# Index preparation by layout and round by round, in one block, in a kernel of lookups and 13 LSTMs

### Which function is being tuned?

```python
FM = [0, 0, 1, 1, 2, 2, 3, 3, 4, 5, 5]
def step(carry, xt):
    h, c = carry
    g = xt @ Wx + h @ Wh + b
    i, f, gg, o = jnp.split(g, 4, axis=-1)
    c = jax.nn.sigmoid(f) * c + jax.nn.sigmoid(i) * jnp.tanh(gg)
    h = jax.nn.sigmoid(o) * jnp.tanh(c)
    return ((h, c), None)
...
m_from = lstm_last(base_emb[from_seq], seq_Wx, seq_Wh, seq_b)
m_to = lstm_last(base_emb[to_seq], seq_Wx, seq_Wh, seq_b)
def enc(ne, fe, Wx, Wh, b, nums, fr):
    x = jnp.concatenate([ne[nums], fe[fr]], axis=-1)
    return lstm_last(x, Wx, Wh, b)
nwf = jax.vmap(enc)(nwf_num_emb[fm], nwf_freq_emb[fm], nwf_Wx[fm], nwf_Wh[fm], nwf_b[fm], nwf_numbers, nwf_freqs)
...
feats = jnp.concatenate([goby_emb[goby_idx], bool_emb[is_indel], bool_emb[matches_ref], m_from, m_to,
                         count_emb[count_fwd], count_emb[count_rev], nwf], axis=-1)
return jax.nn.relu(feats @ reduce_W + reduce_b)
```

### Which lines change?

The host code lays the indices out in the order in which the lookups use them, so that no turning is needed: 352 indices a partition and round, digits made by five elementwise operations on VectorE and stored with two transfers. Rounds 0 and 1 are made ahead of the loop, round 2 in cell 2, each later round in the small cell of an earlier round. Tables and weights come replicated from the host in eight transfers that ScalarE issues. There is one block instead of two, so no wait of all engines between. To fit beside the loop's buffers, `ig` and `tanh_c` have one buffer instead of two, with waits to match. The small gathers are spread: 8 before the loop and 1 a cell, where 36 stood before and 4 a cell followed. The block-diagonal weights are made by GpSimd in two operations instead of by VectorE in four.

```diff
+FIRST_ROUNDS = 2
+ROUND_AT = {(2 if _r == 2 else NUMBER["nwf", _r - 3, 1]): _r for _r in range(FIRST_ROUNDS, NWF_T)}
...
-            def _(sp):
-                for n, src in enumerate((goby_idx, is_indel, matches_ref, count_fwd, count_rev)):
-                    sp.dma_start(few_in[:, n, :], src.rearrange("(b s) -> b s", s=SLOTS)).then_inc(s_few, 16)
-                for k, src in enumerate((from_seq, to_seq)):
-                    sp.dma_start(seq_in[k][:, :], src.rearrange("(b s) t -> b (s t)", s=SLOTS)).then_inc(s_in[k], 16)
-                sp.dma_start(cst[:, :], consts).then_inc(s_cst, 16)
-                for k, src in enumerate((numbers, freqs)):
-                    sp.dma_start(nwf_in[k][:, :].rearrange("p (j c) -> p j c", j=FEATURES),
-                                 src.rearrange("j (b s) t -> b j (s t)", s=SLOTS)).then_inc(s_in[2 + k], 16)
-                for n in range(2):
-                    store_pass(sp, n)
...
-                sp.wait_ge(s_zero, 1)
-                for dst, src in table_dmas:
-                    sp.dma_start(dst, src).then_inc(s_tables, 16)
-                for dst, src in weight_dmas:
-                    sp.dma_start(dst, src).then_inc(s_weights, 16)
-                store_pass(sp, 2)
-                store_pass(sp, 3)
-                for dst, src in row_dmas:
-                    sp.dma_start(dst, src, allow_slow_non_contiguous=True).then_inc(s_rows, 16)
-                store_pass(sp, 4)
-                store_pass(sp, 5)
-                for n in range(2):
-                    sp.wait_ge(s_stored[n], 16 * stores_before(len(PASSES) + n))
-                sp.wait_ge(s_rows, 16 * len(row_dmas))
-
...
-            @block.tensor
-            def _(pe):
-                for n in range(len(PASSES)):
-                    pe.wait_ge(s_digits, n + 1)
-                    for grp in range(GROUPS[n]):
-                        at = groups_before[n] + grp
-                        if at >= 4:
-                            pe.wait_ge(s_evicted, at - 3)
-                        for q in range(4):
-                            block_at = (4 * grp + q) * P
-                            last = nc.tensor.transpose(tp[at % 4][:, q, :], dig[n % 2][:, block_at:block_at + P],
-                                                       ident_bf[:, :])
-                        last.then_inc(s_turned, 1)
-
...
-        ig = sb("ig", [P, 2, 2 * CH], F32, work)
-        tanh_c = sb("tanh_c", [P, 2, 2 * CH], F32, work)
+        EARLY = 8
+        LATE = 1
...
+        ig = sb("ig", [P, 2 * CH], F32)
+        tanh_c = sb("tanh_c", [P, 2 * CH], F32)
+
+        raw = sb("raw", [P, 2, SHARE], I32)
+        near = sb("near", [P, SHARE], I16)
+        wrap = sb("wrap", [P, SHARE], I16)
+        low_of = sb("low_of", [P, 2, SHARE], BF16)
+        high_of = sb("high_of", [P, 2, SHARE], U8)
+
...
+        def in_range(dve, near, wrap, src, rows, to=None):
+            link(dve, nc.vector.tensor_scalar(near, src, float(-rows), float(rows - 1), ALU.max, ALU.min))
+            link(dve, nc.vector.tensor_scalar(wrap, near, 0.0, float(rows), ALU.is_lt, ALU.mult))
+            return nc.vector.tensor_tensor(near if to is None else to, near, wrap, ALU.add)
+
+        def make_few(dve):
+            dve.wait_ge(s_few, 16)
+            for a, b, rows in ((0, 1, 100), (1, 3, 2), (3, 5, 12500)):
+                link(dve, in_range(dve, few_f[:, a:b, :], few_idx[:, a:b, :], few_in[:, a:b, :], rows))
+            nc.vector.tensor_copy(few_idx[:, :, :], few_f).then_inc(s_few_idx, 1)
+
+        def make_tokens(dve):
+            dve.wait_ge(s_tokens, 16)
+            in_range(dve, tok_near, tok_wrap, tok_raw, VOCAB, tok_of).then_inc(tokens_made, 1)
+
+        def load_raw(sp, r):
+            at_least(sp, digits_made, r - 1)
+            sp.dma_start(raw[:, r % 2, :], indices[:, r, :]).then_inc(raw_here[r % 2], 16)
+
+        def make_digits(dve, r):
+            dve.wait_ge(raw_here[r % 2], 16 * (r // 2 + 1))
+            link(dve, in_range(dve, near[:, :], wrap[:, :], raw[:, r % 2, :], NWF_ROWS))
+            at_least(dve, digits_stored[r % 2], 32 * (r // 2))
+            nc.vector.tensor_scalar(low_of[:, r % 2, :].bitcast(I16), near[:, :], 127, LOW_BITS,
+                                    ALU.bitwise_and, ALU.bitwise_or)
+            link(dve, nc.vector.tensor_scalar(wrap[:, :], near[:, :], 7, 7, ALU.logical_shift_right, ALU.bitwise_and))
+            nc.vector.tensor_copy(high_of[:, r % 2, :], wrap[:, :]).then_inc(digits_made, 1)
+
+        def store_digits(sp, r):
+            sp.wait_ge(digits_made, r + 1)
+            for to, of in ((low_dram, low_of), (high_dram, high_of)):
+                sp.dma_start(to[r, :, :, :, :].rearrange("j g u c -> (j g u c)").rearrange("(p c) -> p c", p=P),
+                             of[:, r % 2, :]).then_inc(digits_stored[r % 2], 16)
+
...
             ab_is_done(pool, ("gate", n, 1))
-            at_least(pool, c_ready, n - 1)
-            nc.gpsimd.tensor_tensor(ig[:, n % 2, cols], gates[0][:, n % 2, cols], gates[1][:, n % 2, cols],
+            at_least(pool, c_ready, n)
+            nc.gpsimd.tensor_tensor(ig[:, cols], gates[0][:, n % 2, cols], gates[1][:, n % 2, cols],
...
-            at_least(act, h_ready, n - 1)
-            at_h(tanh_c[:, n % 2, in_sbuf(n)], c_of(n), [(0, 0, wp, None), (1, wp, wq, None)],
+            at_least(act, h_ready, n)
+            at_h(tanh_c[:, in_sbuf(n)], c_of(n), [(0, 0, wp, None), (1, wp, wq, None)],
                  ACT.Tanh).then_inc(tanh_ready, 1)
...
+                sp.dma_start(few_in, few).then_inc(s_few, 16)
+                sp.dma_start(tok_raw, tokens).then_inc(s_tokens, 16)
+                for r in range(FIRST_ROUNDS):
+                    load_raw(sp, r)
+                sp.wait_ge(tokens_made, 1)
+                sp.dma_start(tok_dram.rearrange("t (k h) z o l -> (t k) (h z o l)", k=2), tok_of
+                             ).then_inc(tokens_stored, 16)
+                store_digits(sp, 0)
                 for s in range(2):
                     load_tokens(sp, s)
-                for p in range(LOW_RING):
+                load_pair(sp, 0)
+                store_digits(sp, 1)
+                for p in range(1, LOW_RING):
                     load_pair(sp, p)
-                for dst, src in late_dmas:
-                    sp.dma_start(dst, src).then_inc(s_late, 16)
+                for r in range(FIRST_ROUNDS, FIRST_ROUNDS + 2):
+                    load_raw(sp, r)
                 for s in range(2, 2 + AHEAD):
                     load_tokens(sp, s)
                 for n in range(NCELLS):
@@ -788,6 +664,10 @@
                     s = later_seq(n)
...
+                    if n - 1 in ROUND_AT:
+                        store_digits(sp, ROUND_AT[n - 1])
+                        if ROUND_AT[n - 1] + 2 < NWF_T:
+                            load_raw(sp, ROUND_AT[n - 1] + 2)
...
+                nc.vector.memset(seq_tab[:, :], 0.0)
+                make_few(dve)
+                make_tokens(dve)
+                make_digits(dve, 0)
+                make_x_weights(dve)
+                make_tables(dve)
+                make_digits(dve, 1)
...
-                    if n < 4:
-                        place_nwf_w(dve, *divmod(n, 2))
...
+                    if n in ROUND_AT:
+                        make_digits(dve, ROUND_AT[n])
...
+                pool.wait_ge(s_cst, 16)
+                pool.wait_ge(s_rows, 16)
+                for z in range(2):
+                    place_nwf_w(pool, z)
+                pool.wait_ge(s_small_set, 2)
+                pool.wait_ge(s_few_idx, 1)
+                gather_small(pool, SMALL[:EARLY])
...
+                for dst, src, there in ((cst[:, :], consts, s_cst), (xb_f, seq_x_w, s_x_w),
+                                        (tab_f, tables, s_tables), (seq_wh[:, :, :], seq_h_w, s_h_w),
+                                        (nwf_rows[:, :, :, :], rows, s_rows), (nwf_bias[:, :, :], bias, s_bias),
+                                        (rest_w[:, :], rest_rows, s_late), (seq_out_w[:, :], seq_rows, s_late)):
+                    act.dma_start(dst, src).then_inc(there, 16)
...
+    kinds = [f[k].reshape(FEATURES, LANES, 4, 4, NWF_T) for k in ("r_nwf_numbers", "r_nwf_freqs")]
+    stream = np.empty((NWF_T, NPAIRS, 4, 2, CH), np.int32)
+    for j, pair in enumerate(PAIRS):
+        for u, (ty, m, quads) in enumerate(pair):
+            first, count = SETS[m]
+            unit = kinds[ty][first:first + count, :, quads[0]:quads[-1] + 1]
+            stream[:, j, :, u, :] = unit.transpose(4, 3, 2, 0, 1).reshape(NWF_T, 4, CH)
+    indices = stream.reshape(NWF_T, P, SHARE).transpose(1, 0, 2)
```

More of the change, by code:

```diff
@@ L64 @@
 SET_LAST = [max(j for j, pair in enumerate(PAIRS) if pair[0][1] == m) for m in range(NSETS)]
[L67 to L77, removed]
+SHARE = 2 * FEATURES * B // P
 PAIRS_AT = [[] for _ in CELLS]
@@ L136, in at_least, with build @@
         eng.wait_ge(sem, value)
```

(162 more changed lines are left out.)

126 lines of the change are left out of this document (25 added, 101 removed).

### What does the profiler show before the change?

The page is one execution under the profiler, slowest core; times in us unless marked ns, Lnnn a source line. Parts: engine busy times, 40 slices in busy tenths (PEclk is TensorE's granted clock), DMA queues, the critical chain, the costliest instruction groups (busy, mean ns, idle before and its releaser), DMA issues.

```text
span 1869.1 us, 59759 instructions
## 1 busy us (share of the span) xinstructions
PE 1699.5 (91%) x25092; PEld 780.9 (42%) x25092; DVE 1423.0 (76%) x1279; ACT 1488.3 (80%) x2579; POOL 929.2 (50%) x476
## 2 busy tenths in 40 slices
PE   2157989999999999999999999999999999999995
PEld 2112434444444444444444444444444444444444
DVE  7056668888888788888888888887888888888871
ACT  3235768888888888888888888888888888898883
POOL 7435874445444444545444544545444544545442
PEclk9578999999999999999999999999999999999997
DMA  6696778888888888888888898888888888888831
GB/s 171 103 311 207 233 228 287 283 267 282 276 289 267 279 281 287 275 272 280 284 276 276 277 285 279 283 275 278 284 274 270 288 279 283 276 276 280 283 133 46
DMA packets 166154, 484.24 MB, mean 259 GB/s; under 512 B 53213, under 2 KB 104959, under 8 KB 120831
## 3 DMA queue, kind: packets, MB, share of 16 engines
q1 hardware_dynamic: 163327, 480.27, 78.1%
q0 software_dynamic: 2560, 0.15, 1.2%
HBM read 474.04 MB, written 6.09 MB: 257 GB/s over the span
## 4 chain that ended last, share of the span: by engine, by line
PE 73%; ACT 12%; issue 5%; POOL 1%; DMA 1%; DVE 1%; SPq 0%; DVEq 0%; POOLq 0%
PE ab L648 31%; PE e_ps L571 19%; PE f_ps L648 11%; ACT gate L688 9%; PE ab L598 8%; PE ab L535 3%; ACT tanh_c L688 1%; ACT f_ps L697 1%; ACT gate L697 1%; DMA last_h<-nwf_h 0%; PE e_ps L924 0%; POOL ig L718 0%; POOL small_rows L281 0%; DVE kept L583 0%; DMA low<-last_h 0%
## 5 line engine op out<-in xcount | busy, mean ns | idle before, releaser
L718 POOL TENSOR_TENSOR ig<-gate 128x1024 f32<-128x1024 f32 x192 | 410.8, 2140 | 842.6 <-ACT seq_x L542 568.3
L561 DVE TENSOR_SCALAR hot<-low,cst 128x4096 bf16<-128x4096 bf16 x352 | 451.4, 1283 | 170.4 <-PE e_ps L571 166.3
L571 PE MATMUL e_ps<-hot,tab 128*32 128x512 bf16 x8448 | 529.7, 385 | 26.4 <-DVE kept L583 26.2
L583 DVE SCALAR_TENSOR_TENSOR kept<-high,cst,e_ps 128x1024 f32<-128x1024 uint8 x352 | 449.1, 1276 | 28.8 <-PE e_ps L571 20.0
L648 PE MATMUL ab<-seq_h,seq_wh 64*64 64x512 f32 x3072 | 409.3, 592 | 0.0
L571 PEld LDWEIGHTS e_ps<-hot,tab 128*32 128x32 bf16 x8448 | 204.8, 97 | 409.3 <-issue 251.1
L745 POOL TENSOR_TENSOR seq_h<-gate,tanh_c 128x1024 f32<-128x1024 f32 x128 | 303.7, 2373 | 19.6 <-ACT tanh_c L688 19.6
L695 ACT ACTIVATE gate<-ab 128x1024 f32<-128x1024 f32 x256 | 262.9, 1027 | 17.6 <-PE ab L648 11.7
L688 ACT ACTIVATE tanh_c<-seq_c 64x512 f32<-64x512 f32 (+1 forms) x384 | 241.5, 629 | 12.8 <-DVE seq_c L731 9.7
L688 ACT ACTIVATE gate<-ab 64x512 f32<-64x512 f32 (+1 forms) x384 | 228.4, 595 | 11.5
L697 ACT ACTIVATE gate<-ab,nwf_bias 128x256 f32<-128x256 f32 (+1 forms) x384 | 147.4, 456 | 104.3 <-PE ab L648 100.2
(11 more groups left out here) (77 smaller groups left out, 1674.7 us busy)
## 6 DMA issues: line engine op xcount, KB each, us to landing
low<-low_digits SPq DMA_DIRECT2D x352, 1024.0 KB, 7.3
tok<-seq_tokens SPq DMA_DIRECT2D x128, 384.0 KB, 4.7
high<-high_digits SPq DMA_DIRECT2D x1408, 32.0 KB, 3.4
nwf_in<-in_r_nwf_numbers SPq DMA_DIRECT2D x1, 2816.0 KB, 13.8
nwf_in<-in_r_nwf_freqs SPq DMA_DIRECT2D x1, 2816.0 KB, 21.0
low_digits<-turned SPq DMA_DIRECT2D x8, 352.0 KB, 5.5
high_digits<-turned SPq DMA_DIRECT2D x8, 160.0 KB
low<-last_h SPq DMA_DIRECT2D x11, 64.0 KB
```

Source lines behind the costliest of these rows:

```text
L561: nc.vector.tensor_scalar(hot[:, p % HOT_RING, :, :].rearrange("p u c -> p (u c)"), low[:, p % LOW_RING, :, :].rearrange("p u c -> p (u c) ...
L571: last = nc.tensor.matmul(e_ps[32 * g:32 * g + 32, i, :], tab[:, part, 2 * m + ty, :], hot[:, p % HOT_RING, i, g * CH:(g + 1) * CH], start ...
L583: nc.vector.scalar_tensor_tensor(out=kept[:, p % KEPT_RING, :, :].rearrange("p u c -> p (u c)"), in0=high[:, p % HIGH_RING, :, :].rearrang ...
L718: nc.gpsimd.tensor_tensor(ig[:, n % 2, cols], gates[0][:, n % 2, cols], gates[1][:, n % 2, cols], ALU.mult).then_inc(ig_ready, 1)
```

### How fast was the old version?

| | |
|---|---|
| Time, median of 3 runs | 1870.71 us (1870.64 to 1873.35) |
| Profiled execution: its own time, its span | 1870.87 us, 1869.1 us |
| Busy: TensorE, VectorE, ScalarE, GpSimd | 1699.5, 1423.0, 1488.3, 929.2 us |
| Granted TensorE clock, 50 to 100 us / 1000 to 1100 us | 0.57 / 1.00 |
| Input weights made on VectorE (first to last instruction) | 49.11 to 52.78 us |
| Tables made on VectorE (first to last instruction) | 40.86 to 44.32 us |
| First token comparison starts | 94.81 us |
| First i*g on GpSimd starts | 117.29 us |
| Shares of the chain that ended last | TensorE 73%, ScalarE 12%, issue 5% |

### Did it help?

The edit saved 4.0% of the run time.

The changed kernel takes 1798.24 us (median of 4 runs, 1791.95 to 1799.8) against 1871.07 us before: the ratio is 0.9602, with a 95% interval of 0.9577 to 0.9627. That is 72.8 us less, in the range of 1788 to 1822 us and 6 us under the forecast of 1804.

What follows compares the result with a forecast made beforehand. Up to 94.8 us the wait for the token row bounds the kernel, from about 300 us TensorE. 1870.7 - 72 (earlier start) - 4 (gathers) + 9 (given back in the loop) = 1804 us, range 1788 to 1822.

Steps and rivals of the forecast that it cites:

- the first comparison comes at about 23 us, 72 us less: Head, before the loop: the first token comparison moves from 94.8 to about 23 us, all 72 us on the path.
- fewer gathers on GpSimd may give 4 us: Loop, after the first four cells: fewer gathers on GpSimd may save 4 us.
- the first four cells stay slow: First four cells: no gain, as their lookups want three pairs of broadcast rows each and DMA share is already 0.96.
- digits cost nothing in the small cell, one tanh_c buffer costs 0.3 us a round: Loop: digits fit VectorE's 2.26 us idle; tanh's wait for h costs TensorE 0.3 us, 31 times, 9 us given back.
- The way to the other side: Rival in the loop: digits, waiting and late rows cost TensorE 2.4 us, 31 times; about 1873 us; slower 0.03.

### Why was the prediction right?

The forecast was 1804 us with a range of 1788 to 1822; the kernel took 1798.24 us against 1871.07. The direction, the range and the place of most of the gain were right. The sum had three terms: 72 us for the earlier start, 4 us for fewer gathers, 9 us given back in the loop. The traces show 66.6, 17.2 and 12.1 us for them. So the first two were mis-sized in opposite directions, and that the total came within 6 us is in part luck.

**The main cause of the measured outcome** is that the recurrence starts earlier: the first token comparison on VectorE moved from 94.81 to 28.22 us, 66.6 of the 71.4 us between the profiled spans. All else, gains and losses, nets to 5 us. The runs split that head. With the tables and weights alone in a few large transfers off SyncE, the kernel before took 1857.4 us against 1871.0, and the first comparison came at 80.7 us. With the gathers also dealt out as 8 ahead and 1 a cell it took 1831.06 us against 1873.47, with the first comparison at 65.5 us. The rest of the way, from 65.5 to 28.2 us, is put down to the digits of all rounds, their turning and the wait of all engines between the blocks, which were not taken apart further. With all digits made ahead in the new way, the changed kernel took 1875.5 us, more than the kernel before, so the gain hangs on moving them into the loop.

**The step "the first comparison comes at about 23 us, 72 us less"** was mis-sized by 5 us: it came at 28.2. The term that was off is the range check of the tokens on VectorE. I took it to end at 12 us, from the rate of a 5,632-element operation; it ended at 17.7, as two of its operations took 3.94 and 4.31 us beside GpSimd's two operations on the block-diagonal weights (9.40 to 16.62 us). With GpSimd held back until the digits of the first two rounds were made, they took 0.69 and 1.23 us, the range check ended at 11.4, and the comparison started at 21.7 us, near the forecast. The page "SBUF — State Buffer" of the Trainium skill, section "SBUF: two separate sides", says that VectorE and GpSimd share one pair of ports, which a GpSimd operation, or a VectorE operation in a two-port mode or with two inputs in SBUF, holds for the whole instruction while the other waits. By that rule, as an estimate from the rows, each of the two VectorE operations ends with a GpSimd operation, plus its own time: 9.40 + 3.61 (half of GpSimd's 7.22) + 0.69 = 13.7 us and 16.62 + 1.23 = 17.85 us. The trace, with 13.35 and 17.70, agrees within 0.4 us.

**The step "fewer gathers on GpSimd may give 4 us"** was mis-sized most, and the strongest interplay was missed. By the 11th cell, counted by the start of its i*g (the product that GpSimd makes once a cell), the changed kernel had won 17.2 us beyond the head (83.8 against 66.6). With the gathers put back as before, 36 ahead and 4 a cell, the changed kernel took 1825.57 us, 27 us more. I had read the gathers in the rounds (six cells each) only, where they kept GpSimd busy for 57.13 of the 68.2 us of the first six-cell round, against 35.75 of 58.6 after. I had not asked what becomes of the 36 early ones when the head they hid behind is gone: they hold the first i*g back to 67.5 us instead of 48.0.

**The step "the first four cells stay slow"** was right in its outcome: from the 1st to the 5th i*g they take 62.0 us after and 66.9 before, against about 35 for the same count at the loop's usual pace (4 of 6 cells of 52.57 us). Its reason, the transfers of the lookup rows, was argued from a DMA share of 0.96 between 100 and 150 us, and the traces do not bear it out for all four cells. Over them the share is 0.76 before, falling from 0.98 in their first quarter to 0.54 in their last, and 0.79 after; in the loop it is 0.84 and 0.88. The profile puts no wait in them down to a transfer. The mean granted clock over them is 0.87 in both, and with GpSimd's work on the weights put later they took 55.3 us at 0.96 with the same DMA share. No run tried either cause, so it stays open.

**The step "digits cost nothing in the small cell, one tanh_c buffer costs 0.3 us a round"** was right in its mechanism, and in size for the usual round, which grew from 52.57 to 52.90 us. The digits take 1.8 us of VectorE a round where 1.4 was forecast, and fill its wait before the scaling of c in the small cell. That wait was 2.26 us before; in the changed kernel, with the first and last operation on the digits ahead of it, it is 0.53:

```profile
1006.45 0.34 DVE L314 TENSOR_SCALAR near<-raw 128x352 int16<-128x352 int32 x1
...
1007.93 0.34 DVE L339 CAST high_of<-wrap 128x352 uint8<-128x352 int16 x1
...
1010.01 0.56 DVE L593 TENSOR_TENSOR f_ps<-nwf_c,f_ps 128x384 f32<-128x384 f32 x1 [0.53 <-ACT f_ps L564]
```

Without any digits in the loop the rounds stayed at 52.9; with two tanh_c buffers, and the digits in the loop, they were 52.56 again, and the kernel took 1791.12 us. So the growth belongs to the single buffer: it makes ScalarE's tanh wait for GpSimd, whose share of the chain that ended last went from 1% to 7%, and back to 1% with two buffers. The wait is 0.71 us of ScalarE for the h of the cell before, once a round, where 0.8 had been forecast (the rows it was taken from give 0.72). A second wait of 0.7 us a round, in the small cell, had not been; it is in the waits of ScalarE from 900 to 1425 us (us in total, times, longest):

```profile
ACT tanh_c L555 <- POOL seq_h L612: 7.1, 10, 0.7
ACT tanh_c L555 <- POOL nwf_h L612: 7.0, 10, 0.7
```

Both are gone with two buffers. With no digits in the loop only the second line's wait is left, and the round is 52.89 us all the same, so the first line's wait costs the usual round nothing.

The whole give-back was 12.1 us against 9 forecast. The usual round makes 9.6 of it; the rest is a few longer rounds, up to 1.5 us over the usual, in which TensorE stood about 1 us with nothing in the profile that it waited for. With all digits ahead there was only one, of 0.8 us over. Their cause is not shown.

**The way to the other side**, in which digits and waits both land on TensorE in every round and take 2.4 us of each, did not come: a round lost 0.33 us. TensorE had no slack, but the digits had been put where VectorE waits for ScalarE and not TensorE for VectorE.

### What carries over to other kernels?

When a long head is cut, list everything that ran in its shadow, on every engine: the next longest of them becomes the head, as the 36 gathers did here in two kernels (12.0 us of waiting at the end of the block in one, the first i*g at 67.5 us in the other). A queue that issues 79 small transfers ahead of the stores that others wait for is work on the path, even though no engine shows busy. Work can move into a loop that is bound by one engine at no cost to the usual round if it goes where its engine waits for a third one, as 1.8 us of digits did into a wait of 2.26 us. Buffers given up to make room for it have to be priced by their own waits: the second one of tanh_c was worth 0.33 us a round, the second one of `ig` nothing.

### What did the runs show of the hardware?

- VectorE and GpSimd operations lengthen each other. An int16 operation of 2,048 elements a partition took 3.94 us beside GpSimd operations of 3.6 us each and 0.69 us without them; a comparison of 128x4096 bf16 elements took 4.49 us beside GpSimd operations of 4.4 us each and 1.28 us elsewhere. In the other direction, a gather took GpSimd 0.94 us, and 4.43 to 4.49 us beside VectorE's int16 operations of 1.6 to 3.1 us in the kernel before.
- A block that ends while gathers are still being issued is held by them: in the kernel before with the large transfers alone, the last of 36 gathers ended at 71.1 us and GpSimd's next instruction began at 76.9, with 5.77 us of it in its queue, and SyncE stood 12.0 us for the end of the block. With 8 gathers ahead, the last of which ended at 19.6 us, it stood 0.2 us.
- Small steps through two-deep buffers have a price of their own: with all digits ahead of the loop, 30 rounds of digits made back to back took 2.7 us each, of which the wait for the raw indices to land was 0.9 (26.3 us in all), although VectorE's operations on them take 1.8.
